# A merged hop-and-scan phase reordered with its norm on partitions, the input loaded in four pieces, and the last norm inside the retrieval loop

## The edit

1. *Load.* `load_phase` is gone. The four 512-token pieces of x are loaded by themselves, pieces 0, 2 and 3 issued by ACT and piece 1 by SP, behind the gate's first two weights and ahead of `load_first`; the first cut waits for its own piece. ACT's table for the gate is loaded ahead of that.
2. *Chain.* The sums are no longer turned. DVE adds the residual to x with features on partitions, straight from the sums (`residual`, o 2); PE averages over the features with a matrix of 1/256 (`mean`, o 3); DVE subtracts (`centre`, o 3); ACT squares (o 4); PE averages the squares (o 5); ACT takes the power -1/2 through Ln and Exp (o 5), so that it needs no other table; DVE refines it by one Newton step and scales (`normalize`, o 6). Rank, B and C and dt keep their slots; `times` is at o 12.
3. *Slots.* In PE's stream the chain's and y's products stand ahead of the hop of the slot. ACT begins a slot with `low(k-2)`. DVE does the chain's and y's steps right behind `gated`, save for `centre` and the cut. Lanes are placed by halves: `HALVES_AT` gives how many halves lie in each slot of 25, from slot 40 on (0 at o 6, 12, 19 and 21), and two a slot from 115 on.
4. *Lanes and y.* The first lane's result is added to x by POOL, so that y holds the residual; from lane 41 on PE sums the lanes, not POOL. Behind the last hop the scan uses four banks in place of two. ACT copies the turned y (o 3, 4 of the y stage), and its norm takes three more steps of the y stage, which is eleven slots long. 
5. *Last norm.* `add_out` takes the statistics of its tile; groups of 4, 4, 4, 3 and 1 tiles (`NORM_ENDS`) get their root two iterations behind, are scaled by `normalize_out` three behind, ahead of `add_out`, and are stored by SP. The last two groups come behind the loop.

The core of the diff:

```diff
...
+                sp.sem_inc(w_low, HALVES)
+                for j in range(HALVES):
+                    sp.dma_start(w[j][:, :, :], D["gate_w"][j, :, :].rearrange("p (k f) -> p k f", k=KD)
+                                 ).then_inc(w_loaded[j], 16)
+                sp.dma_start(M.xT[:, :, BLK:2 * BLK], xT_rows[:, :, BLK:2 * BLK]).then_inc(x_loaded[1], 16)
+                load_first(sp)
...
+                for b in (0, 2, 3):
+                    t = slice(b * BLK, (b + 1) * BLK)
+                    nc.scalar.dma_start(M.xT[:, :, t], xT_rows[:, :, t]).then_inc(x_loaded[b], 16)
...
+                    act.wait_ge(x_loaded[b], 16)
                     nc.scalar.activation(M.xH[:, :, t], M.xT[:, :, t], ACT.Copy).then_inc(x_high, 1)
...
-LANE_AT = {lane_slot(l): l for l in range(LANES)}
...
+HALVES_AT = (2, 1, 1, 1, 2, 1, 0, 2, 2, 2, 1, 1, 0, 2, 2, 1, 2, 1, 2, 0, 1, 0, 2, 1, 2)
...
+def lane_slots():
+
+    at, slot = [], FTILES + START
+    for h in range((NBLK - 1) * HALVES_OF_LANES):
+        while at.count(slot) == HALVES_AT[slot % FTILES]:
+            slot += 1
+        at.append(slot)
+    slot = max(at[-1] + 1, NBLK * FTILES + START)
+    return at + [slot + h // LAST_RATE for h in range(HALVES_OF_LANES)]
...
+                def mean(i, use, of):
+                    spare_is_free(i, use)
+                    for c in range(KD):
+                        last = nc.tensor.matmul(spare[:, :], mean_of[:, :], of(c), start=(c == 0), stop=(c == KD - 1))
+                    last.then_inc(spare_full, 1)
...
                 for k in range(BLEND_SLOTS):
-                    if k + 1 < JOBS:
-                        rows(k + 1)
-                    if 1 <= k <= JOBS:
-                        rest(k - 1)
-                    if 2 <= k < JOBS + 2:
-                        sums(k - 2)
                     i, o = chain_at(k)
-                    if o == 2:
+                    if o == 3:
                         pe.wait_ge(kept, (i + 1) * KD)
...
+                    if k + 1 < JOBS:
+                        rows(k + 1)
+                    if 1 <= k <= JOBS:
+                        rest(k - 1)
+                    if 2 <= k < JOBS + 2:
+                        sums(k - 2)
+                    for h in halves(k - 1):
+                        if h % KD == KD - 1 and h // KD >= PE_FROM:
+                            gather_y(h // KD)
...
+                    if n == 0:
+                        if i >= 2:
+                            pool.wait_ge(spare_full, SPARE[i - 2, "y1"] + 1)
+                        to = M.xT[:, :, block_of(i)]
+                    else:
+                        pool.wait_ge(y_added, l)
+                        to = y[i % 2][:, :, :]
+                    nc.gpsimd.tensor_tensor(y[i % 2][:, :, :], to, hc[l % 2][:, :, :], ALU.add).then_inc(y_added, 1)
...
+                    if 2 <= l < PE_FROM + 2:
+                        add_y(l - 2)
...
+                def squares(i):
+                    act.wait_ge(spare_free, SPARE[i, "mean"] + 1)
+                    nc.scalar.activation(log[:, :, :], M.xT[:, :, block_of(i)], ACT.Square).then_inc(squared, 1)
+
+                def roots(i):
+                    act.wait_ge(spare_full, SPARE[i, "var"] + 1)
+                    nc.scalar.activation(e[:, 0, :], spare[:, :], ACT.Ln, bias=eps[:, 0:1]).then_inc(root_step, 1)
+                    act.wait_ge(root_step, 2 * i + 1)
+                    nc.scalar.activation(e[:, 1, :], e[:, 0, :], ACT.Exp, scale=-0.5).then_inc(root_step, 1)
...
+                    mine = halves(k)
+                    i, o = chain_at(k)
+                    if 2 <= k <= JOBS + 1:
+                        low(k - 2)
                     if k < JOBS:
                         relu(k)
-                    if lane is not None:
-                        factors(lane, 0)
+                    for h in mine[:1]:
+                        factors(*divmod(h, KD))
                     if 1 <= k <= JOBS:
                         high(k - 1)
-                    if lane is not None:
-                        factors(lane, 1)
-                    if 1 <= k <= JOBS:
-                        low(k - 1)
-                    if k % FTILES == 14 and FTILES <= k < (NBLK - 1) * FTILES:
+                    for h in mine[1:]:
+                        factors(*divmod(h, KD))
+                    if o == 0 and FTILES <= k < (NBLK - 1) * FTILES:
                         cut_x(k // FTILES + 1)
...
+                def residual(i):
+                    dve.wait_ge(summed, (i + 1) * FTILES)
+                    for d in range(KD):
+                        x = M.xT[:, d, block_of(i)]
+                        nc.vector.scalar_tensor_tensor(x, x, 2.0, acc[d][:, :], ALU.mult, ALU.add).then_inc(kept, 1)
+
+                def centre(i):
+                    dve.wait_ge(spare_full, SPARE[i, "mean"] + 1)
+                    x = M.xT[:, :, block_of(i)]
+                    nc.vector.tensor_tensor(x, x, spare[:, :].unsqueeze(1).broadcast_to([P, KD, BLK]), ALU.subtract
+                                            ).then_inc(spare_free, 1)
...
+                def normalize(i):
+                    dve.wait_ge(root_step, 2 * i + 2)
+                    x = M.xT[:, :, block_of(i)]
+                    root_of = e[:, 1, :]
+                    then(nc.vector.scalar_tensor_tensor(spare[:, :], spare[:, :], LN_EPS, root_of, ALU.add, ALU.mult))
+                    now()
+                    then(nc.vector.tensor_tensor(spare[:, :], spare[:, :], root_of, ALU.mult))
+                    now()
+                    then(nc.vector.scalar_tensor_tensor(spare[:, :], spare[:, :], 3.0, root_of, ALU.subtract, ALU.mult))
+                    now()
+                    nc.vector.scalar_tensor_tensor(x, x, -0.5, spare[:, :].unsqueeze(1).broadcast_to([P, KD, BLK]),
+                                                   ALU.mult, ALU.mult).then_inc(spare_free, 1)
...
-                    lane = LANE_AT.get(k)
+                    mine = halves(k)
+                    i, o = chain_at(k)
                     if k < JOBS:
                         gated(k)
-                    if lane is not None:
-                        scan(lane, 0)
-                        scan(lane, 1)
-                        weigh(lane, 0)
-                        weigh(lane, 1)
-                    if k % FTILES == 14 and FTILES <= k < (NBLK - 1) * FTILES:
+                    if o == 2:
+                        residual(i)
+                    if o == 6:
+                        normalize(i)
+                    if o == 12:
+                        times(i)
+                    y_i, y_o = y_at(k)
+                    if y_o == 2 and STATES * (y_i + 1) > PE_FROM:
+                        keep_y(y_i)
+                    if y_o == 5:
+                        y_stats(y_i)
+                    if y_o == 7:
+                        y_normalize(y_i)
+                    for h in mine:
+                        scan(*divmod(h, KD))
+                    for h in mine:
+                        weigh(*divmod(h, KD))
+                    if o == 1 and FTILES <= k < (NBLK - 1) * FTILES:
                         cut_x(k // FTILES + 1)
...
+        NORM_ENDS = [3, 7, 11, 14, 15]
...
+                    if I - 2 in NORM_ENDS:
+                        roots(NORM_ENDS.index(I - 2))
...
                     nc.vector.tensor_tensor(M.x[:, T, :], ps_out[:, 0:DM], M.x[:, T, :], ALU.add
                                             ).then_inc(S["added"], 1)
+
+                    after(dve, "added", T + 1)
+                    then(nc.vector.bn_stats(M.stats[:, T, :], M.x[:, T, :]))
+                    if T in NORM_ENDS:
+                        g = NORM_ENDS.index(T)
+                        now()
+                        for t in range(NORM_STARTS[g], T + 1):
...
+                def normalize_out(g):
...
+                    for t in range(NORM_STARTS[g], NORM_ENDS[g] + 1):
+                        last = nc.vector.tensor_scalar(M.x[:, t, :], M.x[:, t, :], mv[:, t, 0:1], rstd[:, t:t + 1],
+                                                       ALU.subtract, ALU.mult)
+                    last.then_inc(S["normed"], 1)
...
+                    if I - 3 in NORM_ENDS:
+                        normalize_out(NORM_ENDS.index(I - 3))
                     if live(I - 1):
                         add_out(I - 1)
...
-        layernorm_phase(nc, M, D["out"], stats_ready=False)
...
```

318 lines of the change are left out of this document (160 added, 158 removed).

## The computation

```python
x = _layernorm(x + _L0_attn_ref(x, ...))   # gated linear attention with decay, 32 heads of 64
x = _layernorm(x + _L0_ffn_ref(x, ...))    # flat + 2 shared experts + 16 routed ones, top 4, hidden 176
x = _layernorm(x + _L1_attn_ref(x, ...))   # selective scan over sequences of 256, 16 states
x = _layernorm(x + _L1_ffn_ref(x, ...))    # retrieval of experts by product keys
```

## Baseline

| | us |
|---|---|
| median of 3 runs | 1951.35 (1949.29 to 1952.52) |
| the profiled execution | 1966.93 |
| its span | 1965.1 |
| PE busy | 1698.9 (86%) |
| DVE busy | 1163.6 (59%) |
| ACT busy | 903.2 (46%) |
| POOL busy | 559.4 (28%) |

### One profiled run, no edit

The page is one execution under the profiler, slowest core; times in us unless marked ns, Lnnn a source line. Parts: engine busy times, 40 slices in busy tenths (PEclk is TensorE's granted clock), DMA queues, the critical chain, the costliest instruction groups (busy, mean ns, idle before and its releaser), DMA issues. The chain is left out here.

```text
span 1965.1 us, 42044 instructions
## 1 busy us (share of the span) xinstructions
PE 1698.9 (86%) x16336; PEld 1328.0 (68%) x16336; DVE 1163.6 (59%) x2948; ACT 903.2 (46%) x1594; POOL 559.4 (28%) x469
## 2 busy tenths in 40 slices
PE   6999999999999894997977878355889999999996
PEld 5888888888888683775755656023367777778885
DVE  0024434443444574233867858794488889789985
ACT  4533333323332443555765656332355556556652
POOL 1233423342333402801855756651000000000000
PEclk9999999999999897999997888587999999999998
DMA  2000000000000204322533535244121121212111
GB/s 88 21 1 25 21 4 24 24 20 4 24 24 20 90 1 144 108 81 86 162 114 98 152 95 123 71 111 135 59 88 45 51 83 46 88 45 89 61 73 45
DMA packets 73956, 129.98 MB, mean 66 GB/s; under 512 B 13456, under 2 KB 40208, under 8 KB 71320
## 3 DMA queue, kind: packets, MB, share of 16 engines
q1 hardware_dynamic: 73516, 127.66, 20.8%
q10 hardware_dynamic: 300, 0.41, 0.1%
HBM read 125.28 MB, written 2.77 MB: 65 GB/s over the span
## 5 line engine op out<-in xcount | busy, mean ns | idle before, releaser
L544 POOL TENSOR_TENSOR g_sb_squares_sum<-g_sb_squares_sum,at_sb_qT 128x512 f32<-128x512 f32 x64 | 81.8, 1279 | 309.9 <-ACT at_sb_qT L475 309.9
L1971 ACT ACTIVATE re_sb_z<-re_ps_misc 128x512 bf16<-128x512 f32 x192 | 107.5, 594 | 131.6 <-PE re_ps_misc L1785 87.7
L1444 DVE TENSOR_TENSOR_SCAN mo_ps_a<-mo_ps_a,mo_sb_bx 128x512 f32<-128x512 f32 x128 | 149.8, 1215 | 29.1 <-POOL mo_sb_bx L1257 19.1
L1257 POOL TENSOR_TENSOR mo_sb_bx<-mo_sb_dtx,mo_sb_bs 128x1024 f32<-128x1024 f32 x64 | 152.2, 2381 | 29.9 <-DVE mo_ps_a L1444 26.3
L1437 DVE TENSOR_TENSOR mo_ps_h<-mo_ps_h,mo_sb_gate 128x512 f32<-128x512 f32 x100 | 69.5, 695 | 142.3 <-ACT mo_ps_h L1291 142.3
L1266 POOL TENSOR_TENSOR mo_sb_y<-mo_sb_y,mo_sb_hc 128x1024 f32<-128x1024 f32 x45 | 107.1, 2380 | 103.4 <-DVE mo_sb_hc L1460 72.1
L1872 PE MATMUL re_ps_out<-re_sb_up,re_sb_W 128*128 128x256 f32 x512 | 122.6, 384 | 1.0 <-ACT re_sb_W L1956 0.9
L1361 ACT ACTIVATE mo_ps_a<-mo_sb_dt,mo_sb_decay 128x512 f32<-128x512 f32 x128 | 86.8, 690 | 77.6 <-DVE mo_sb_hc L1460 48.7
L506 DVE COPY at_sb_state<-at_ps_state_sum 128x128 f32<-128x128 f32 x64 | 18.6, 290 | 168.8 <-PE at_ps_state_sum L420 168.8
L1872 PEld LDWEIGHTS re_ps_out<-re_sb_up,re_sb_W 128*128 128x128 f32 x512 | 97.1, 193 | 20.5 <-issue 6.0
L515 DVE SCALAR_TENSOR_TENSOR g_sb_gated<-at_ps_out,at_sb_nw,g_sb_gated 128x512 f32 x64 | 48.0, 751 | 94.3 <-ACT at_sb_qT L475 94.3
(11 more groups left out here) (258 smaller groups left out, 4660.5 us busy)
## 6 DMA issues: line engine op xcount, KB each, us to landing
re_sb_b_all<-re_b SPq DMA_DIRECT2D x16, 2048.0 KB, 8.0
mo_sb_bs<-mo_bc SPq DMA_DIRECT2D x64, 256.0 KB, 3.8
mo_sb_cs<-mo_bc SPq DMA_DIRECT2D x64, 256.0 KB, 4.3
mo_sb_gate<-mo_gates SPq DMA_DIRECT2D x36, 256.0 KB, 3.2
mo_sb_w<-in_w_dram SPq DMA_DIRECT2D x10, 640.0 KB, 9.5
at_sb_w<-in_qkv_w_dram SPq DMA_DIRECT2D x18, 256.0 KB, 3.0
mo_sb_gate<-mo_gates SPq DMA_DIRECT2D x20, 192.0 KB, 2.7
mo_sb_gate<-mo_gates SPq DMA_DIRECT2D x16, 224.0 KB, 2.9
```

The costliest lines, as they stand in the source:

```text
L1257: nc.gpsimd.tensor_tensor(bx[l % 2][:, :, :], dtx[:, :, :], bs[l % NS][:, :].unsqueeze(1).broadcast_to([P, KD, BLK]), ALU.mult).then_inc(b ...
L1444: nc.vector.tensor_tensor_scan(a[d][:, :], a[d][:, :], bx[l % 2][:, d, :], 0.0, ALU.mult, ALU.add).then_inc(scanned, 1)
L1971: nc.scalar.activation(z[:, n, :, 4 * j:4 * j + 4, :], misc[j % 2][:, :].rearrange("p (r a t) -> p a r t", r=4, a=2), ACT.Copy).then_inc(S ...
```

## On the chip

Change in run time: -3.2%.

The changed kernel takes 1890.1 us (median of 4 runs, 1888.3 to 1893.6) against 1951.9 (1949.3 to 1961.3) on the same occasion: a ratio of 0.968, 95% interval 0.964 to 0.971. That is 62 us less where 79 were forecast, inside the range and 4 us above the forecast's own. The profiled execution took 1888.3 us (span 1886.5), 78.6 us less than the profiled one of before.

| us | before | after | change | forecast |
|---|---|---|---|---|
| start to the gate's first product | 18.99 | 9.96 | -9.0 | -10.6 |
| to slot 25 of the blend | 844.9 | 845.2 | +0.3 | 0 |
| slots 25 to 49 | 110.1 | 89.1 | -21.0 | -16.1 |
| slots 50 to 74 | 124.0 | 107.4 | -16.7 | -20 |
| slot 75 to the end of the blend | 259.6 | 232.0 | -27.6 | -26.2 |

The account below looks back on a forecast made before the run. No engine was full; a block's serial chain cost the blend its time beyond the slots. Head -10.6, blend -59.3, tail -3, last norm -10.6 and loop +4 sum to -79.5 us: forecast 1872 us (1860 to 1886, chance 0.52), range 1842 to 1902.

Parts of the forecast that it names:

- What bounds the kernel: Blend: plain slots 3.02 us set by PE, whole-lane slots 4.05 set by DVE, the rest a block's chain running engine after engine.
- Head: Start to the gate's first product: 18.99 us becomes 8.4, 10.6 less; ends 8.1 to 13.8.
- now it needs block 0 alone: Head: the gate's first product needs only the first 512 KB piece of x, landing in 5.2 us, so it starts at 8.4.
- a term of 8.1: Head, low end of the saving: 8.1 us if block 0 lands no earlier than the whole load did.
- Blend, slots 25 to 49: Blend with twelve lane halves only: 92.5 us by slot sum plus 1.5 for hand-overs, 94 instead of 110.1.
- Blend, slots 50 to 99: Two lane blocks: slot sum 101 plus 3 for POOL, 104 us each instead of 124.0 and 127.2; ends 92 and 114.
- Hand-overs at nothing where a hop is queued: Blend chain: hand-overs cost nothing with a whole hop queued ahead on PE; without that cover, some 6 us a block.
- Tail: Blend behind the lane blocks: block 3's chain unchanged at 53.1 us, lanes and y 63 for 66.5; 3 us less.
- Last norm and loop: After the last sum 16.7 us becomes 6.1, 10.6 less; the retrieval loop takes 4 us more, ends nothing and 17.6.
- between forecast and rival: Rival: the retrieval loop gives the last norm back, 17.6 us exposed instead of 4, total 1886 us; chance 0.06.
- The slow rival: Blend: PE waits drop TensorE's clock to half level, +144 us through both lane blocks, a time near 2016; chance 0.03.
- with the same share: Whole kernel: median taken as 0.8% below the profiled execution after the change too, so saving 79 us and time 1872.

Follow-up runs that it names:

- the short execution of before: The kernel before, unchanged, profiled once more along with timed runs: this profiled execution took 1950.7 us, the shortest of nine (1950.7 to 1960.9, median 1955.7).

## Review

### Why the prediction was right or wrong

- **What bounds the kernel:** right. Slots plain, with a lane, and with the chain in series were the three prices, and the serial part went: slots 50 to 99 take 4.3 and 4.2 us on average (4.1 to 4.2 said), DVE is 90 and 89% busy, and the clock is 0.95 and 0.93 (0.95 said). How much of it the norm on partitions brought by itself and how much the new order, no run separates; with PE's products behind their hop slots 25 to 99 took 338.6 us, for 355.3 before and 297.4 in the changed kernel.
- **Head:** the size was off by 1.6 us, and the step that failed is "now it needs block 0 alone". It also needed ACT's counter, queued behind the waits for pieces that it had no use for. The other half of that step was wrong too: with the counter early, PE outran the later pieces, and the gate stage gained nothing. The Trainium skill ("DMA: Bandwidth & Descriptors", section "Issuing engines are not separate DMA queues") says that transfers from several issuing engines interleave on the same DMA engines. That the pieces then land together, for a term of 8.1, was the prediction's own step from there; they landed at 5.2, 7.2, 9.8 and 9.9 us (ACT's first cut began at 5.25 and the second waited till 9.80), so the 9.0 measured have another cause.
- **Blend, slots 25 to 49:** 89.1 for 94. The 1.5 us for hand-overs were not needed, and the slots came out 3.4 under their sum of 92.5: what one slot lost the next ones gave back in part (5.6 us at slot 35, then 2.6 at 36 and 1.0 at 38), which a sum of the longer engine slot by slot leaves out.
- **Blend, slots 50 to 99:** 107 and, for 24 slots, 101 for 104 each. The sum is near, two terms are not. The step sizes were put at 4.9 us and took 9.5, and slot 21 with y's scaling at 4.5 and took 5.7 and 5.5. The row read for them came from slots in which POOL had no work; the step that failed is taking a duration of DVE without asking what POOL does then, though the earlier trace rows showed the price on another instruction. POOL was priced by its own sum (3 us) and cost about 7 a block by collisions: 7.2 and 6.6 us less with its addition cut short, 7.9 and 6.2 less with all its work, moved out of the way. The Trainium skill ("SBUF — State Buffer", section "Who interferes with whom") states the mechanism: DVE's instructions with both inputs in SBUF contend with GpSimd instructions that read SBUF, those in a mode that uses both ports contend with GpSimd too, and one blocks the other for its whole length. The trace agrees for the additions: 1.22 alone, 3.2 to 3.3 beside POOL, by turns, and in the same lane slots the scans with one input in PSUM stay at 1.2. The scalings, with one input of full size, took 5.2 for 1.38; whether they run in such a mode, the trace does not tell.
- **Hand-overs at nothing where a hop is queued:** right, and the price of losing the cover was too low: 13 us a block, not 6, with ACT's order as changed.
- **Tail:** -7 for -3 by gating 99 to the end, part of it clock: against the 134.0 us of the short execution of before it is -3.
- **Last norm and loop:** -11.6 and +6.8 for -10.6 and +4. The late tiles cost about what was forecast (3.5 to 5.5 us). By the middle of all executions the retrieval grew by some 10 us, between forecast and rival, and the sum had no term for PE's stands without a named wait, which grew by some 4.
- **The slow rival:** PE did stand 7.4 us, and its next products took 0.63 us, but the clock was 0.95 and 0.93 over those blocks.
- **From the trace to the median:** this is the step that made 79 out of 62. The profiled execution lay 0.8% above the median, and I carried the saving over "with the same share". But the changed kernel has no such 0.8%: its profiled execution is the shortest of its four. The 15 us were mostly clock, in an execution at the long end of a wide spread: between it and the short execution of before (span 1948.8) lie 16.2 us, 9.3 of them from slot 75 to the end of the blend, which the change shortens, and 4.3 in the retrieval, which it does not. Against the short execution the changed kernel saves 62.3 us of span, and two terms miss: 18.4 us are saved from slot 75 to the end of the blend for 26.2, and the retrieval is 11.1 longer for 4. The saving was to be read against an execution near the median. The mechanism of the blend stood, the baseline did not. The baseline alone put the forecast 15 us off, and the median of 1890.1 fell into the range because the range is wide.

### What to carry to other kernels

Before a step of DVE is put into a slot because DVE is free there, look at what POOL does in that slot, if the step works on SBUF alone; one late load upstream can put the two on top of each other. Pull a product ahead of the work that hides it, and let the reader of its result come behind the work that others wait for. And take the baseline of a sum from an execution at the median: a trace 0.8% off can carry a fifth of the expected gain.

### What the runs showed that was not expected

- The gate's first products take 0.63 us each and later ones 0.40. In the changed kernel they start at 9.96 and take 0.63 till 15.1; started at 7.97 and stopped for 1.5 us in between, they take 0.63 till 17.2. The earlier start bought nothing.
- Executions of one program differ by up to 20 us (1948.7 to 1969.2) and follow the mean granted clock, about 1.3 us for 0.001.
- A DVE addition of 1024 columns takes 1.22 us alone and 3.2 to 3.3 beside a POOL instruction on SBUF, and POOL 2.4 and 2.9 to 3.3: both pay. DVE's four scalings of 256 columns, with one input of that size, take 1.38 alone and 5.2 beside POOL.
- In the retrieval PE stands 7 to 12 us in all where the profile names no wait, some 4 us more in the changed kernel than before, and with the norm apart too.
